# Segment sums of a graph kernel in 128x32 column tiles, with a block's own rows copied by GpSimd

## The chip, the cores and the metric

The kernel runs on one core of a Trainium2 chip. The metric is the device time of one execution in microseconds (us), as the median of several runs. Profiles are of one execution, taken by the hardware profiler. The core's engines are TensorE (PE; PEld is its weight load), VectorE (DVE), ScalarE (ACT), GpSimd (POOL) and SyncE (SP), which issues DMAs.

## The reference

Four graph layers run one after another on 12500 nodes of 64 features, each followed by a residual and a layer norm. The 212500 edges are fixed (100000 random pairs in both directions and a loop for each node). What matters here is that nearly every layer takes sums over edges:

```python
agg = jax.ops.segment_sum(x[src], dst, num_segments=n)
mean = agg / jnp.maximum(cnt, 1.0)[:, None]
```

Layer 0 projects `[h, mean]`, normalises rows and takes a batch norm; layer 1 is two such convolutions and a projection; layer 2 is a message network with edge attributes (its own stage, which the change doesn't touch); layer 3 takes means over both directions, `src` to `dst` and `dst` to `src`.

## The kernel before

**Stages.** `sort_stage` sorts the edges, once, into cells: nodes are cut into 100 blocks of 128, and a cell holds up to 32 edges (`CELL`) between a source block and a destination block. What doesn't fit goes into two spill tiles of 128 edges (`SPILLS`). Then come `cell_pass` for layer "mean", the batch norm, `cell_pass` for "sage1" and "sage2", `edge_pass`, and `cell_pass` for "bwd" and "both". The change is in `cell_pass`; its five runs are called the five passes.

**A cell pass.** The source rows lie in `k.parts3` as three bf16 parts (high, middle, low), 3 x 64 = 192 columns for each of 100 blocks, with a column of ones as the 193rd where degrees are counted (mean and bwd). A pass goes over 98 destination blocks in 14 chunks of 7 (`CT`); a loop body holds two chunks, the first body is written out ahead of the loop. For one destination block:

- SyncE loads the block's row of 3200 edge positions, broadcast to 128 partitions (L1487, `rows16`).
- VectorE (`sel`) compares it with the lane number (L1558, `hot`, 128x3200), which gives the one-hot matrices that pick source rows, and then makes 28 one-hot matrices of 128x128 (L1562, `pick`): one for the block's own rows (the loops), two for spilled edges, 25 for the 25 quads. A quad is four cells, 128 edges.
- TensorE gathers (`gather`, L1679): for each cell a product with a 128x32 piece of `hot` as weights and 192 columns of `k.parts3` moving, four cells of a quad into the four 32-row strips of `ps_rows`. 100 products to a block.
- ScalarE copies gathered rows to SBUF as bf16 (L1651, `got`), a batch of four quads (`BATCH`) at a time, from two PSUM buffers.
- TensorE sums (`segment`): full 128x128 products into `ps_sum`, accumulated: `pick` 0 with the block's own rows `mine`, read straight from `k.parts3` at an address that register arithmetic gives (L1697), `pick` 1 and 2 with the spilled rows (L1699), then `pick` 3 + q with `got` for quad q (L1701).
- VectorE (`finish`) adds the three parts (L1594; L1592 and L1593 ahead of it where degrees are counted) and scales to a mean in `both_rows` (L1605).

**Order.** On TensorE a body is, batch by batch, `gather(i, m)`, `segment(i, m - 1)`, then `work.tensor`, the dense part of the chunk before (`CellWork`): transposes of f32 rows (L1210) at batches 3 and 6 and a projection (L1228, L1235) at batch 9, in sage2 three such units at later batches too, in bwd none. A chunk has 44 batches (`CHUNK_BATCHES`), 6.25 to a block. A gather waits until VectorE has made `hot` and ScalarE has copied the batch but one before (`copied`); a segment waits for the copy of its batch and its picks. On VectorE a block is `sel(i, d)`, then `finish(i, d - 1)`, then a step of `CellWork`; the picks of block d wait for the segments of d - 2 (`segmented`), and `finish` for those of d - 1. GpSimd makes one copy a chunk: the chunk's own rows from `k.x` or `k.h` to `both_rows` for the dense part (L1538), or in bwd the means to `k.h` (L1533). `after(eng, sem, value)` is a wait that is left out where the value isn't positive.

Of the kernel before, what the change touches and what calls it, by code (L numbers as in the profile page):

```python
# [11 lines left out]
BF16 = mybir.dt.bfloat16  # L12
# [8 lines left out]
CT = 7  # L21
NCH = NT // CT
ROUND = NCH // 2
CW = CT * D
# [13 lines left out]
CELL = 32  # L38
QUAD = P // CELL
QUADS = BLOCKS // QUAD  # L40
# [4 lines left out]
SPILLS = 2  # L45
ROW = BLOCKS * CELL
PARTS = 3 * D
PITCH = PARTS + 2
OPS = 1 + SPILLS + QUADS
PAIR = 2 * CT  # L50
BATCH = 4
CHUNK_BATCHES = -(-CT * QUADS // BATCH)
BODY_BATCHES = 2 * CHUNK_BATCHES
# [866 lines left out]
def after(eng, sem, value):  # L920

    if not isinstance(value, int) or value > 0:
        eng.wait_ge(sem, value)
# [212 lines left out]
def quads_of(m):  # L1136


    half, at = divmod(m, CHUNK_BATCHES)
    return [(CT * half + n // QUADS, n % QUADS)  # L1140
            for n in range(at * BATCH, min((at + 1) * BATCH, CT * QUADS))]


def batch_of(d):


    half, j = divmod(d, CT)
    return CHUNK_BATCHES * half + (QUADS * j + QUADS - 1) // BATCH


def column(t, at, n=1):

    return t[:, bass.ds(at, n)] if not isinstance(at, int) else t[:, at:at + n]
# [262 lines left out]
def cell_pass(nc, k, table, layer):  # L1416


    counting, reverse = layer in ("mean", "bwd"), layer == "bwd"
    wide = PARTS + counting  # L1420
    with stage(nc) as (ctx, sem):
        rows_in = [sem(f"c_rows_in{b}") for b in range(2)]
        hot_ready, pick_ready = sem("c_hot_ready"), sem("c_pick_ready")
        gathered, copied, segmented, freed = (
            sem("c_gathered"), sem("c_copied"), sem("c_segmented"), sem("c_freed"))
        summed, own_ready, turned = sem("c_summed"), sem("c_own_ready"), sem("c_turned")
        step, chunk_step, columns_ready = sem("c_step"), sem("c_chunk_step"), sem("c_columns_ready")
        high_ready, middle_ready, rest_ready, low_ready = (
            sem("c_high_ready"), sem("c_middle_ready"), [sem(f"c_rest_ready{e}") for e in range(2)],
            [sem(f"c_low_ready{e}") for e in range(2)])  # L1430
        fetched, cleared, go = sem("c_fetched"), sem("c_cleared"), sem("c_go")
        work = CellWork(nc, k, ctx, sem, layer)
        ps_rows = [psum(nc, ctx, f"c_ps_rows{b}", 1024) for b in range(2)]
        ps_sum = [psum(nc, ctx, f"c_ps_sum{b}") for b in range(2)]
# [2 lines left out]
        at = [0]  # L1437

        def piece(n):
            at[0] += n  # L1440
            return words[:, at[0] - n:at[0]]
# [3 lines left out]
        start = at[0]  # L1445
        pick = [piece(OPS * P).rearrange("p (q n) -> p q n", n=P) for _ in range(2)]
        got = [piece(BATCH * (PARTS + 1)) for _ in range(4)]
# [8 lines left out]
        def corner(n):  # L1456
            where[0] += n
            return k.bench[:, where[0] - n:where[0]]
# [5 lines left out]
        spill_raw = corner(SPILLS * D)  # L1464
        spill_rest = corner(SPILLS * D)
        spill_col = corner(BLOCKS * SPILLS).rearrange("p (b h) -> p b h", h=SPILLS)
        spill_parts = corner(SPILLS * PITCH // 2).bitcast(BF16).rearrange("p (h f) -> p h f", h=SPILLS)

        cells = k.dst_rows if reverse else k.src_rows
# [2 lines left out]
        fresh = layer != "both"  # L1472
        whole = lambda c: k.parts3[:, c * CT:(c + 1) * CT, :]
        term = lambda c, n: whole(c)[:, :, n * D:(n + 1) * D]
        t3 = lambda t: t.rearrange("p (t f) -> p t f", f=D)
        spill_term = lambda n: spill_parts[:, :, n * D:(n + 1) * D]
        own = lambda e: [c for c in range(NCH) if c % 2 == e]
# [30 lines left out]
        @block.gpsimd  # L1508
        def _(pool):
            pool.memset(spill_parts[:, :, PARTS:PARTS + 1], 1.0)  # L1510
            if fresh:
                pool.memset(k.parts3[:, 0:NT, PARTS:PARTS + 1], 1.0)
                pool.memset(k.parts3[:, NT:BLOCKS, :], 0.0)
            for h in range(SPILLS):
                pool.indirect_dma_start(
                    spill_raw[:, h * D:(h + 1) * D], None, table[0:NP, :],
                    bass.IndirectOffsetOnAxis(ap=k.spill_at[:, fetch_by + h:fetch_by + h + 1], axis=0)
                ).then_inc(fetched, 16)
            split(pool, 1)
            pool.wait_ge(high_ready, chunks + 1)  # L1520
            pool.tensor_tensor(t3(spill_rest), t3(spill_raw), spill_term(0), ALU.subtract).then_inc(rest_ready[1], 1)
            pool.wait_ge(middle_ready, chunks + 1)
            pool.tensor_tensor(spill_term(2), t3(spill_rest), spill_term(1), ALU.subtract).then_inc(low_ready[1], 1)
            own_rows = both_rows[:, :, 0:D]
            mean_rows = both_rows[:, :, D:P]

            def body(i):
                for h in range(2):
                    c = 2 * i + h
                    if reverse:  # L1530
                        pool.wait_ge(summed, (c + 1) * CT)
                        pool.sem_inc(go)
                        pool.tensor_copy(t3(column(k.h, c * CW, CW)), mean_rows).then_inc(turned, 1)  # L1533
                    else:
                        after(pool, work.turned, c * (2 * work.units) - 2 * (work.units - 1))
                        pool.sem_inc(go)
                        own_from = k.h if layer in ("sage2", "both") else k.x
                        pool.tensor_copy(own_rows, t3(column(own_from, c * CW, CW))).then_inc(summed, 1)  # L1538

            body(0)  # L1540
            with pool.Fori(1, NCH // 2) as i:
                body(i)

        @block.vector
        def _(dve):
# [118 lines left out]
        @block.tensor  # L1664
        def _(pe):
            pe.wait_ge(low_ready[1], (len(own(1)) if fresh else 0) + 1)
            if fresh:
                pe.wait_ge(low_ready[0], len(own(0)))

            def gather(i, m):  # L1670
                n = i * BODY_BATCHES + m
                quads = quads_of(m)
                pe.wait_ge(hot_ready, i * PAIR + quads[-1][0] + 1)
                after(pe, copied, n - 1)
                for s, (d, q) in enumerate(quads):
                    at = s // 2 * 512 + s % 2 * wide
                    for c in range(QUAD):
                        cell = QUAD * q + c
                        mm = pe.matmul(ps_rows[m % 2][c * CELL:(c + 1) * CELL, at:at + wide],  # L1679
                                       hot[d % 2][:, cell * CELL:(cell + 1) * CELL],  # L1680
                                       k.parts3[:, cell, 0:wide], start=True, stop=True)
                mm.then_inc(gathered, 1)

            def segment(i, m):
                n = i * BODY_BATCHES + m
                quads = quads_of(m) if m >= 0 else [(d - PAIR, q) for d, q in quads_of(BODY_BATCHES - 1)]
                pe.wait_ge(copied, n + 1)
                pe.wait_ge(pick_ready, OPS * (i * PAIR + quads[-1][0]) + 1 + SPILLS + quads[-1][1] + 1)
                for s, (d, q) in enumerate(quads):
                    out = ps_sum[d % 2][:, 0:wide]  # L1690
                    if q == 0:
                        after(pe, freed, i * PAIR + d - 1)
                        pe.sem_inc(go)
                        at = i * PAIR + d
                        mine = (k.parts3[:, bass.ds(at, 1), 0:wide].rearrange("p o f -> p (o f)")
                                if not isinstance(at, int) else k.parts3[:, at, 0:wide])
                        pe.matmul(out, pick[d % 2][:, 0, :], mine, start=True, stop=False)  # L1697
                        for h in range(SPILLS):
                            pe.matmul(out, pick[d % 2][:, 1 + h, :], spill_parts[:, h, 0:wide],  # L1699
                                      start=False, stop=False)  # L1700
                    mm = pe.matmul(out, pick[d % 2][:, 1 + SPILLS + q, :], got[m % 4][:, s * wide:(s + 1) * wide],  # L1701
                                   start=False, stop=q == QUADS - 1)
                mm.then_inc(segmented, 1)

            def body(i, first=False):
                for m in range(BODY_BATCHES):
                    gather(i, m)
                    if m > 0 or not first:
                        segment(i, m - 1)
                    if m >= CHUNK_BATCHES or not first:  # L1710
                        work.tensor(pe, 2 * i + m // CHUNK_BATCHES - 1, m % CHUNK_BATCHES, both_rows, summed)

            body(0, True)
            with pe.Fori(1, NCH // 2) as i:
                body(i)
            segment(NCH // 2, -1)
            for m in range(CHUNK_BATCHES):
                work.tensor(pe, NCH - 1, m, both_rows, summed)
# [834 lines left out]
```

## Time and profile before

| | |
|---|---|
| time, median of 3 runs | 7571.95 us (7569.15 to 7574.66) |
| the profiled execution's own time | 7565.63 us |
| its span, first to last instruction | 7563.8 us |
| mean granted TensorE clock | 0.793 |
| busy: PE, PEld | 5245.1 us (69%), 3593.4 us (48%) |
| busy: DVE, ACT, POOL | 4931.1 us (65%), 2829.6 us (37%), 2960.9 us (39%) |

The page gives busy time over the whole span, in which stages with different limits follow one another: sorting up to about 1387 us, the pass mean to 2160, batch norm to 2320, sage1 to 3050, sage2 to 3900, the edge layer to 6110, bwd to 6800 and both to the end. A stage is to be read by itself. Where a timeline line has a count (x16), it merges that many instructions, and its second number is the time from the first one's start to the last one's end. Matmuls overlap, so their ends say little and their starts much.

### The profile page before, as it was taken

The numbers are of one execution on the slowest core, as the hardware profiler recorded it, in microseconds if no ns is written. First come the engines' busy times: TensorE is split into PE (matmuls) and PEld (weight loads), VectorE is DVE, ScalarE is ACT, GpSimd is POOL, SyncE is SP. The second block draws the span as 40 slices with busy tenths as digits, with TensorE's granted clock in tenths as the row PEclk, the third lists the DMA queues.
The fourth block names the chain that finished last, engine by engine and source line by source line (L and its number), as shares of the span: only waits on it lengthen the run. The fifth ranks groups of instructions, "written<-read, shape, count | busy, mean of one in ns | idle before, by whom it ended". The sixth has DMA issues, their size and how long they took to land. (4 is left out here: it accounts for less than half of the span.)

```text
span 7563.8 us, 215822 instructions
## 1 busy us (share of the span) xinstructions
PE 5245.1 (69%) x75735; PEld 3593.4 (48%) x75735; DVE 4931.1 (65%) x22363; ACT 2829.6 (37%) x3960; POOL 2960.9 (39%) x3969
## 2 busy tenths in 40 slices
PE   1444444688866999899975655555555679989888
PEld 0222222355533555565644555455555545555555
DVE  4666666888989888887762222222222279989888
ACT  0000000466645776666640000000000057766666
POOL 3999999300001000100007777777777720000000
PEclk8666666799987999899885565665666689999999
DMA  3000000222213333222222222222222223333332
GB/s 45 6 6 6 6 6 6 72 103 100 101 68 104 120 121 121 96 102 97 102 67 52 55 53 55 54 53 54 53 54 54 54 95 120 122 115 118 116 115 96
DMA packets 410225, 556.32 MB, mean 74 GB/s; under 512 B 289377, under 2 KB 292641, under 8 KB 409334
## 3 DMA queue, kind: packets, MB, share of 16 engines
q1 hardware_dynamic: 282692, 475.10, 19.3%
q0 software_dynamic: 53600, 54.86, 3.8%
q10 hardware_dynamic: 73042, 14.13, 0.9%
q8 instruction: 602, 9.86, 0.5%
q14 instruction: 289, 2.37, 0.1%
HBM read 520.42 MB, written 17.33 MB: 71 GB/s over the span
## 5 line engine op out<-in xcount | busy, mean ns | idle before, releaser
L1651 ACT CAST room<-c_ps_rows 128x768 bf16<-128x768 f32 (+1 forms) x3080 | 2462.0, 801 | 1218.2 <-PE c_ps_rows L1679 1112.4
L1562 DVE TENSOR_SCALAR room<-iota,bench 128x128 bf16<-128x128 bf16 x13720 | 2283.9, 248 | 0.2 <-issue 0.2
L1679 PE MATMUL c_ps_rows<-yw_nm,room 128*32 128x192 bf16 (+1 forms) x49000 | 1645.2, 255 | 404.6 <-DVE room L1558 306.3
L1008 POOL DMA_INDIRECT bench<-table_pre,idx x1661 | 1615.7, 973 | 597.4 <-issue 490.9
L1701 PE MATMUL c_ps_sum<-room 128*128 128x192 bf16 (+1 forms) x12250 | 1672.0, 255 | 125.9 <-ACT room L1651 11.4
L1679 PEld LDWEIGHTS c_ps_rows<-yw_nm,room 128*32 128x32 bf16 x49000 | 911.2, 97 | 927.0 <-issue 790.1
L1701 PEld LDWEIGHTS c_ps_sum<-room 128*128 128x128 bf16 x12250 | 917.7, 100 | 711.8 <-DVE room L1562 369.6
L914 DVE TENSOR_TENSOR yw_nm<-ps_attr,bench 128x512 f32<-128x512 f32 x208 | 143.8, 691 | 1481.9 <-DMA bench<-table_pre,idx 1481.9
L906 PE MATMUL ps_attr<-mats,yw_nm 64*128 64x64 f32 x3328 | 407.0, 418 | 907.5 <-DVE yw_nm L914 898.0
L906 PEld LDWEIGHTS ps_attr<-mats,yw_nm 64*128 64x128 f32 x3328 | 374.0, 320 | 970.2 <-issue 970.2
L1072 ACT ACTIVATE yw_nm<-yw_nm 128x512 f32<-128x512 f32 x208 | 131.0, 630 | 1841.4 <-DVE yw_nm L914 1841.4
L442 POOL TENSOR_TENSOR yw_nm<-yw_nm 128x104 bf16<-128x104 bf16 x1900 | 803.3, 459 | 23.5
L640 PE MATMUL s_ps_rank<-yw_nm,upper 128*128 128x416 bf16 x500 | 267.2, 534 | 751.1 <-POOLq L447 747.2
L1105 PE MATMUL ps_seg<-bench,yw_nm 128*64 128x128 f32 x3322 | 723.1, 408 | 0.0
L1105 PEld LDWEIGHTS ps_seg<-bench,yw_nm 128*64 128x64 f32 x3322 | 653.9, 220 | 24.4
L536 DVE SCALAR_TENSOR_TENSOR bench<-yw_nm,s_ps_rank 128x104 bf16<-128x104 bf16 x2000 | 374.6, 258 | 402.8 <-PE s_ps_rank L643 402.8
L1538 POOL COPY room<-h_nm 128x448 f32 (+1 forms) x28 | 16.4, 586 | 1455.8 <-PE n_ps_turn L1210 1455.8
L1538 POOL COPY room<-x_nm 128x448 f32 (+1 forms) x28 | 17.0, 607 | 1401.9 <-PE n_ps_turn L1210 1401.9
L1558 DVE TENSOR_SCALAR room<-room,lane 128x3200 bf16<-128x3200 bf16 x490 | 517.5, 1056 | 29.4 <-PE c_ps_rows L1679 12.5
L640 PEld LDWEIGHTS s_ps_rank<-yw_nm,upper 128*128 128x128 bf16 x500 | 70.0, 140 | 842.0 <-POOLq L447 764.4
L711 ACT CAST small<-s_ps_cells 104x64 bf16<-104x64 f32 x100 | 21.3, 213 | 1175.6 <-PE s_ps_src L664 694.1
L454 POOL TENSOR_TENSOR yw_nm<-yw_nm 128x1280 bf16<-128x1280 bf16 x100 | 330.1, 3301 | 42.2 <-POOL yw_nm L442 32.5
(299 smaller groups left out, 4512.9 us busy)
## 6 DMA issues: line engine op xcount, KB each, us to landing
room<-cell_src_rows SPq DMA_DIRECT2D x392, 800.0 KB, 4.2
room<-cell_dst_rows SPq DMA_DIRECT2D x98, 800.0 KB, 4.2
yw_nm<-in_attr SPq DMA_DIRECT2D x208, 256.0 KB, 2.8
bench<-table_pre,idx POOLq DMA_INDIRECT x1661
yw_nm<-room SPq DMA_DIRECT2D x100, 60.0 KB, 2.3
idx<-in_cols SPq DMA_DIRECT2D x208, 8.0 KB
first<-in_first SPq DMA_DIRECT2D x208, 0.5 KB
table_x<-x_nm SPq DMA_DIRECT2D x14, 224.0 KB, 2.4
```

Source lines behind the costliest of these rows:

```text
L442: last = pool.tensor_tensor(target, sums[b][:, t, :], hot[u][:, t, :], ALU.add)
L454: pool.tensor_tensor(value[b], slot[b].unsqueeze(2).to_broadcast([P, SPAN, 2, CELL]), span[u][:, 1:3, :].rearrange("p f t -> p t f").unsqu ...
L536: last = dve.scalar_tensor_tensor(junk[:, t_, :], hot[u][:, t_, :], 1.0, rank_bank(j)[:, at_:at_ + HOT], ALU.mult, ALU.mult, accum_out=ran ...
L640: pe.matmul(out, k.upper[:, :], hot[u][:, tiles, :], start=True, stop=False)
L906: mm = pe.matmul(ps[:, h * 512 + q * D:h * 512 + (q + 1) * D], attr[h * D:(h + 1) * D, q * P:(q + 1) * P], mat(k, "We_edge", h * D), start ...
L1008: pool.indirect_dma_start(k.gath[b][:, t, 0:D], None, table[0:NP, :], bass.IndirectOffsetOnAxis(ap=k.idx[b][:, t:t + 1], axis=0)).then_inc ...
L1105: mm = pe.matmul(ps_seg[u % 2][0:D, 0:WINDOW], rows[:, halves[t], :], k.oneh[u % 2][:, t, :], start=t == 0, stop=t == tiles_of(j, u) - 1)
L1558: dve.tensor_scalar(hot[b], rows16[b], k.lane1[:, 0:1], None, ALU.is_equal).then_inc(hot_ready, 1)
L1562: dve.tensor_scalar(pick[b][:, q, :], k.iota1[:, :], columns[:, j, q:q + 1], None, ALU.is_equal).then_inc(pick_ready, 1)
L1651: act.copy(got[m % 4][:, 0:BATCH * wide].rearrange("p (a c) -> p a c", a=2), ps_rows[m % 2][:, :].rearrange("p (a c) -> p a c", a=2)[:, :, ...
L1679: mm = pe.matmul(ps_rows[m % 2][c * CELL:(c + 1) * CELL, at:at + wide], hot[d % 2][:, cell * CELL:(cell + 1) * CELL], k.parts3[:, cell, 0: ...
L1701: mm = pe.matmul(out, pick[d % 2][:, 1 + SPILLS + q, :], got[m % 4][:, s * wide:(s + 1) * wide], start=False, stop=q == QUADS - 1)
```

## The change

The segment products are issued as four products of 128x32 each, as the gather's are: for each of the four 32-column pieces of a `pick` (`hot_of`) one product into the 32-row strip of `ps_sum` that belongs to it, with the same moving rows. 28 products of a block become 112, with as many weight loads. The moving operand `mine` no longer comes from `k.parts3` at a computed address: GpSimd copies the block's own rows (192 or 193 bf16 columns) to one of two fixed buffers, once the block two before is summed, and TensorE waits for the copy (`mine_ready`, in the place of an unused semaphore). GpSimd's copy per chunk moves into `rows(c)` and is called behind the copy for the chunk's third block (in bwd, behind that for the second block of the next chunk). GpSimd waits at the start until the low parts are ready.

```diff
--- before.py
+++ after.py
@@ -1428,7 +1428,7 @@
         high_ready, middle_ready, rest_ready, low_ready = (
             sem("c_high_ready"), sem("c_middle_ready"), [sem(f"c_rest_ready{e}") for e in range(2)],
             [sem(f"c_low_ready{e}") for e in range(2)])
-        fetched, cleared, go = sem("c_fetched"), sem("c_cleared"), sem("c_go")
+        fetched, mine_ready, go = sem("c_fetched"), sem("c_mine_ready"), sem("c_go")
         work = CellWork(nc, k, ctx, sem, layer)
         ps_rows = [psum(nc, ctx, f"c_ps_rows{b}", 1024) for b in range(2)]
         ps_sum = [psum(nc, ctx, f"c_ps_sum{b}") for b in range(2)]
@@ -1464,6 +1464,7 @@
         spill_raw = corner(SPILLS * D)
         spill_rest = corner(SPILLS * D)
         spill_col = corner(BLOCKS * SPILLS).rearrange("p (b h) -> p b h", h=SPILLS)
+        mine = [corner(PITCH // 2).bitcast(BF16) for _ in range(2)]
         spill_parts = corner(SPILLS * PITCH // 2).bitcast(BF16).rearrange("p (h f) -> p h f", h=SPILLS)
 
         cells = k.dst_rows if reverse else k.src_rows
@@ -1527,19 +1528,37 @@
             def body(i):
                 for h in range(2):
                     c = 2 * i + h
-                    if reverse:
-                        pool.wait_ge(summed, (c + 1) * CT)
+                    for d in range(h * CT, (h + 1) * CT):
+                        n = i * PAIR + d
+                        after(pool, segmented, i * BODY_BATCHES + batch_of(d - 2) + 1)
                         pool.sem_inc(go)
-                        pool.tensor_copy(t3(column(k.h, c * CW, CW)), mean_rows).then_inc(turned, 1)
-                    else:
-                        after(pool, work.turned, c * (2 * work.units) - 2 * (work.units - 1))
-                        pool.sem_inc(go)
-                        own_from = k.h if layer in ("sage2", "both") else k.x
-                        pool.tensor_copy(own_rows, t3(column(own_from, c * CW, CW))).then_inc(summed, 1)
-
+                        own_part = (k.parts3[:, bass.ds(n, 1), 0:wide].rearrange("p o f -> p (o f)")
+                                    if not isinstance(n, int) else k.parts3[:, n, 0:wide])
+                        pool.tensor_copy(mine[d % 2][:, 0:wide], own_part).then_inc(mine_ready, 1)
+                        if not reverse and d % CT == 2:
+                            rows(c)
+                        if reverse and d % CT == 1 and (h > 0 or not isinstance(i, int)):
+                            rows(c - 1)
+
+            def rows(c):
+                if reverse:
+                    pool.wait_ge(summed, (c + 1) * CT)
+                    pool.sem_inc(go)
+                    pool.tensor_copy(t3(column(k.h, c * CW, CW)), mean_rows).then_inc(turned, 1)
+                else:
+                    after(pool, work.turned, c * (2 * work.units) - 2 * (work.units - 1))
+                    pool.sem_inc(go)
+                    own_from = k.h if layer in ("sage2", "both") else k.x
+                    pool.tensor_copy(own_rows, t3(column(own_from, c * CW, CW))).then_inc(summed, 1)
+
+            if fresh:
+                pool.wait_ge(low_ready[0], len(own(0)))
+                pool.wait_ge(low_ready[1], len(own(1)) + 1)
             body(0)
             with pool.Fori(1, NCH // 2) as i:
                 body(i)
+            if reverse:
+                rows(NCH - 1)
 
         @block.vector
         def _(dve):
@@ -1667,6 +1686,10 @@
             if fresh:
                 pe.wait_ge(low_ready[0], len(own(0)))
 
+            def hot_of(d, q, c):
+
+                return pick[d % 2][:, q, c * CELL:(c + 1) * CELL]
+
             def gather(i, m):
                 n = i * BODY_BATCHES + m
                 quads = quads_of(m)
@@ -1690,16 +1713,17 @@
                     out = ps_sum[d % 2][:, 0:wide]
                     if q == 0:
                         after(pe, freed, i * PAIR + d - 1)
-                        pe.sem_inc(go)
-                        at = i * PAIR + d
-                        mine = (k.parts3[:, bass.ds(at, 1), 0:wide].rearrange("p o f -> p (o f)")
-                                if not isinstance(at, int) else k.parts3[:, at, 0:wide])
-                        pe.matmul(out, pick[d % 2][:, 0, :], mine, start=True, stop=False)
+                        pe.wait_ge(mine_ready, i * PAIR + d + 1)
+                        for c in range(QUAD):
+                            pe.matmul(out[c * CELL:(c + 1) * CELL, :], hot_of(d, 0, c), mine[d % 2][:, 0:wide],
+                                      start=True, stop=False)
                         for h in range(SPILLS):
-                            pe.matmul(out, pick[d % 2][:, 1 + h, :], spill_parts[:, h, 0:wide],
-                                      start=False, stop=False)
-                    mm = pe.matmul(out, pick[d % 2][:, 1 + SPILLS + q, :], got[m % 4][:, s * wide:(s + 1) * wide],
-                                   start=False, stop=q == QUADS - 1)
+                            for c in range(QUAD):
+                                pe.matmul(out[c * CELL:(c + 1) * CELL, :], hot_of(d, 1 + h, c),
+                                          spill_parts[:, h, 0:wide], start=False, stop=False)
+                    for c in range(QUAD):
+                        mm = pe.matmul(out[c * CELL:(c + 1) * CELL, :], hot_of(d, 1 + SPILLS + q, c),
+                                       got[m % 4][:, s * wide:(s + 1) * wide], start=False, stop=q == QUADS - 1)
                 mm.then_inc(segmented, 1)
 
             def body(i, first=False):
```

## Rows read from the trace of the kernel before

**Rows 1.** The page: its head, and TensorE's and VectorE's busy tenths in 40 slices.

```profile
span 7563.8 us, 215822 instructions
...
PE   1444444688866999899975655555555679989888
...
DVE  4666666888989888887762222222222279989888
```

**Rows 2.** Stretches: length, then busy PE, PEld, DVE, ACT, POOL (x count); clock; DMA.

```profile
1512.70:2095.00 582.30, 493.53 (x9229) 309.66 (x9227) 521.30 (x2581) 363.12 (x473) 5.75 (x10) 0.92 0.28 101
2429.50:2938.90 509.40, 471.04 (x9228) 297.20 (x9228) 442.89 (x2220) 359.56 (x463) 5.85 (x10) 0.97 0.35 121
3178.00:3783.80 605.80, 564.51 (x9688) 363.47 (x9691) 487.51 (x2320) 376.85 (x521) 5.62 (x10) 0.92 0.29 101
6213.60:6698.30 484.70, 442.41 (x8972) 271.50 (x8964) 449.37 (x2410) 353.74 (x442) 8.91 (x10) 0.98 0.33 122
6903.90:7436.10 532.20, 476.22 (x9234) 301.16 (x9230) 475.38 (x2301) 360.96 (x473) 5.76 (x10) 0.97 0.34 115
```

**Rows 3.** VectorE's waits, same stretches and order: us in total, times, longest.

```profile
DVE bench L1592 <- PE c_ps_sum L1701: 21.5, 12, 2.6
...
DVE bench L1594 <- PE c_ps_sum L1701: 40.5, 24, 3.9
...
DVE bench L1594 <- PE c_ps_sum L1701: 92.2, 39, 4.3
...
DVE bench L1592 <- PE c_ps_sum L1701: 7.4, 16, 1.7
...
DVE bench L1594 <- PE c_ps_sum L1701: 33.1, 15, 5.8
```

**Rows 4.** Timeline, pass both: start, us, engine, line, operation, xcount [idle before <-releaser].

```profile
6952.30 0.29 PEld L1679 LDWEIGHTS c_ps_rows<-yw_nm,room 128*32 128x32 bf16 x16 [0.16 <-issue]
...
6952.74 0.50 PE L1701 MATMUL c_ps_sum<-room 128*128 128x192 bf16 x4
...
6952.86 1.68 ACT L1651 CAST room<-c_ps_rows 128x768 bf16<-128x768 f32 x2 [0.25 <-PE c_ps_rows L1679]
...
6953.18 0.51 PE L1679 MATMUL c_ps_rows<-yw_nm,room 128*32 128x192 bf16 x16
...
6953.78 0.28 PEld L1701 LDWEIGHTS c_ps_sum<-room 128*128 128x128 bf16 x4 [0.32 <-DVE room L1562]
...
6954.23 0.51 PE L1679 MATMUL c_ps_rows<-yw_nm,room 128*32 128x192 bf16 x16
```

**Rows 5.** Timeline: two full products in a row, and the next block's own rows.

```profile
6955.72 0.34 PE L1701 MATMUL c_ps_sum<-room 128*128 128x192 bf16 x2
...
6956.00 0.25 PE L1697 MATMUL c_ps_sum<-yw_nm,room 128*128 x1
```

**Rows 6.** Timeline: a gather of 12 tiled products.

```profile
6960.38 0.43 PE L1679 MATMUL c_ps_rows<-yw_nm,room 128*32 128x192 bf16 x12
```

**Rows 7.** Timeline: full segment products, then full transposes.

```profile
6965.18 0.28 PEld L1701 LDWEIGHTS c_ps_sum<-room 128*128 128x128 bf16 x4 [0.31 <-issue]
...
6965.47 0.42 PEld L1210 LDWEIGHTS n_ps_turn<-ident,room 128*128 128x128 f32 x4
```

**Rows 8.** Timeline: VectorE's 28 comparisons of three blocks.

```profile
6952.32 4.64 DVE L1562 TENSOR_SCALAR room<-iota,bench 128x128 bf16<-128x128 bf16 x28
...
6959.03 4.64 DVE L1562 TENSOR_SCALAR room<-iota,bench 128x128 bf16<-128x128 bf16 x28
...
6965.52 5.01 DVE L1562 TENSOR_SCALAR room<-iota,bench 128x128 bf16<-128x128 bf16 x28
```

**Rows 9.** Timeline: GpSimd's copy of a chunk's rows.

```profile
6969.92 0.56 POOL L1538 COPY room<-h_nm 128x448 f32 x1 [54.40 <-PE n_ps_turn L1210]
```

**Rows 10.** VectorE's comparisons by line, ns min/median/max: L1562 in 6960:6972, L1558 in 6200:6700.

```profile
L1562 DVE TENSOR_SCALAR room<-iota,bench x51: 244/247/622, 6959.8 to 6969.9; 128x128 bf16<-128x128 bf16 x51
...
L1558 DVE TENSOR_SCALAR room<-room,lane x73: 1045/1052/1450, 6200.0 to 6698.3; 128x3200 bf16<-128x3200 bf16 x73
```

## The prediction

> **What bounds the kernel now.** The profile's head and its 40 slices come first [rows 1]: five cell passes (slices 9 to 20 and 34 to 40, but for the short batch norm stage in 12 and 13) have TensorE and VectorE at 7 to 9 tenths together, so neither share alone says which one matters. The change touches only these passes. I cut ten chunks (70 blocks) out of the middle of each pass, in the order mean, sage1, sage2, bwd, both [rows 2], and read in the same stretches who VectorE waited for [rows 3]. A chunk now takes 58.2, 50.9, 60.6, 48.5 and 53.2 us; VectorE is busy for 52.1, 44.3, 48.8, 44.9 and 47.5 us of it. Its wait at the end of a block (`finish`, L1592 or L1594, for the segment sum) is 21.5, 40.5, 92.2, 7.4 and 33.1 us in ten chunks. So VectorE is almost the bound in bwd, nearly so in mean, TensorE's path holds it up in sage2, and sage1 and both stand between.
>
> What sets TensorE's path shows in the timeline [rows 4]. A gather batch (16 products on 128x32 tiles) starts at 6952.30, a segment batch (4 products on the full array) at 6952.74, the next gather at 6953.18: 0.44 us each. The work in each is four steps of about 0.08 us (2 full products in a row span 0.34 and 4 span 0.50 [rows 4, 5]; 12 tiled products span 0.43 [rows 6] and 16 span 0.51), so 0.32 us of the 0.44 is streaming and 0.12 a gap. The gap stands where the form changes. From the full segment product to the full transpose there is none: loads start at 6965.18, run 0.28, and the transposes' loads follow at 6965.47 [rows 7]. Then every second segment waits longer: gather at 6953.18, end after 0.51, ScalarE's two copies from 6952.86 to 6954.54, segment at 6953.78, gather again at 6954.23. The loop gather, copy (0.84, half of 1.68), segment, gather returns after 1.93 us for two batches (6952.30 to 6954.23), while ScalarE's copies alone need 1.68.
>
> **TensorE, forms.** Removed: 28 full products per block; added: 112 tiled ones. The trace has no tiled segment product. Its nearest row is the gather: four 32-column products side by side advance at the pace of one full one, 0.08 us [rows 4, 6], loads included. Hence 28 steps of 0.08 stay 28 steps of 0.08, and all of the gain is in gaps. In the loop above only the gap behind the segment (segment start to next gather) lies on the path, since the one ahead of it is hidden by the wait for ScalarE: 1.93 - 0.12 = 1.81 us for two batches. A chunk has 44 batches, 22 pairs: 22 x 0.12 = 2.6 us. The ends: nothing, if ScalarE or picks already cover it, and 1.93 - 1.68 = 0.25 per pair (5.5 us) if the loop falls to ScalarE's own pace.
>
> The Trainium skill ("TensorEngine Tiling (Array Packing)", Key Properties) states that changing the tiling mode drains TensorE; by that rule, the trace agrees at 0.12 us a change. A rule that speaks against the edit: the same page (Performance Considerations) says that column tiling disables Fast Weight Load, and "TensorE: Matmul & The Clock Gate" (LDWEIGHTS) gives columns/1.2 ns for a load. My estimate from these pages is 4 x 26.7 = 107 ns of loads for a step, were they in line, so 28 x 27 = 0.75 us more a block and a loss; the gather's row, 16 such loads in 0.29 us [rows 4], says that they are not in line.
>
> Transposes and projections of the chunk before (`CellWork`) are full products. Behind a segment they now meet a change of form: 3 places in a chunk (two turns, one product), 9 in sage2, none in bwd. Each costs 0.1 us: -0.3, and -0.8 in sage2. All else about them stays.
>
> **TensorE, own rows.** The register arithmetic for the address of `mine` goes. Here it left a gap (L1701 x2 at 6955.72, L1697 at 6956.00, 0.28 for two steps of 0.08 [rows 5]), 0.12 that may be hidden where TensorE waits for picks anyway; halfway between 0.12 and 0, 0.06, gives 7 x 0.06 = 0.4 us a chunk. The new wait for `mine_ready` takes the place of a semaphore increment. Behind it stand this block's segment and the next gather; but the copy can start when block d-2 is summed, a whole block (6.7 us: two blocks' 28 comparisons begin at 6952.32 and 6959.03 [rows 8]) ahead, against well under 2 us for a copy. Free, unless that lead vanishes.
>
> TensorE's path per chunk thus gains 2.6 + 0.4 = 3.0, less the new changes: 2.7 in sage1, 2.2 in sage2.
>
> **What is late next.** VectorE. Its instructions are untouched, so a pass cannot gain more than its waits in `finish`: 2.15 (mean), 4.05, 9.2, 0.75 (bwd), 3.3 us a chunk. Taken with TensorE's 2.7 to 3.0, the gains before any new cost are mean 2.15, sage1 2.7, sage2 2.2, bwd 0.75, both 3.3 minus little: 11.1 us over five passes, x 14 chunks = 155 us.
>
> **GpSimd's copies.** 490 copies of 128x192 (193 when counting) bf16. The nearest row is its copy of 128x448 f32: 0.56 us [rows 9]. Beside it a VectorE comparison of 128x128 that takes 0.247 took 0.622, and the 28 of that block took 5.01 us instead of 4.64 [rows 8, 10]: 0.37 us of VectorE for one copy. A 128x3200 comparison met by one takes 1.450 instead of 1.052 [rows 10]: 0.40. By elements the new copy costs VectorE 0.37 x 192/448 = 0.16 us; the ends are 0 (it falls where VectorE reads PSUM or waits) and 0.37 (the loss does not shrink with the size). I take 0.16, since both stretches follow the copy's data rather than the comparison's length. When block d-2 is summed in a pass that VectorE bounds, it is in the 28 comparisons of block d-1, so every copy meets one; in sage1 and sage2, TensorE's path leaves VectorE 1.35 and 7 us a chunk to absorb it in. Cost: 7 x 0.16 = 1.1 us a chunk in mean, bwd and both, 3 x 14 x 1.1 = 48 us. GpSimd's row copies are moved behind the copy for d = 2 (in bwd, d = 1 of the next chunk); their readers come a chunk later (in bwd `finish` of the block begun just before, with a comparison block of over 5 us ahead of it): nothing.
>
> Beside this the Trainium skill's rule is harsher ("SBUF — State Buffer", Who interferes with whom): between GpSimd and a VectorE operation in a 2-port mode, whoever issues first holds the shared port pair for its whole instruction. By it and the row of 0.56 us, a copy would cost its full 0.24 us, not 0.16; the trace's 0.37 lost beside 0.56 lies below that.
>
> Not priced: TensorE's instruction count grows (by 490 blocks x 84 products x 2 = 82,000, with the loads), which could matter if fetching fell behind; no stretch of the tiled gather shows it, 16 loads of a batch run in 0.29 us [rows 4]. The granted clock is 0.92 to 0.98 in the five stretches [rows 2]; the streaming per chunk is equal and the period shorter, so I leave it.
>
> **Sum.** Per chunk: mean 2.15 - 1.1 = 1.0; sage1 2.7; sage2 2.2; bwd 0.75 - 1.1 = -0.4; both 3.3 - 1.1 = 2.2; together 7.7, x 14 = 108 us. The profiled execution took 7565.6 us (span 7563.8, 1.8 around it), 6.4 below the median 7572.0 of the timed runs; 7572 - 108 = 7464 us.
>
> **Rivals.**
> - *The path falls to ScalarE's pace, and copies cost nothing.* Then a chunk gains 2.15, 4.05, 5.5 + 0.4 - 0.8 = 5.1, 0.75 and 3.3: 15.4 x 14 = 215 us, 7357 us. For it: VectorE mostly sits in PSUM reads or waits when a block is summed if TensorE stays late. Against: the chain through gather and copy is longer than 1.68.
> - *The lock holds for the whole copy* (0.56 x 192/448 = 0.24): the three bound passes give 6.2 - 5.0, sage1 4.05 - 1.7 = 2.4, sage2 2.2: 5.8 x 14 = 81 us, 7491 us; at 0.37 a copy, 6.2 - 7.8 + 1.5 + 2.2 = 2.1 x 14, 7543 us.
> - *Slower: GpSimd's copies give back more than the gaps.* The place is VectorE's comparisons in mean, bwd, both and sage1. The gain is used up when (6.2 + 4.05 + 2.2) = 28 p, at p = 0.44 us a copy. If a copy costs as much as the longest comparison met by one, 0.62 us: 12.45 - 17.4 = -4.9 x 14, 69 us slower, 7641 us. For: the 0.40 row is near the point. Against: those copies carry over twice the elements.
> - *The tiles don't run side by side*, as four products share one moving operand, unlike in the gather: 28 x 3 x 0.08 = 6.7 us a block, 490 blocks, 3300 us slower, about 10,860 us. Against: the gather's loads and products differ in nothing else.
>
> **Chances.** Forecast (7400 to 7510, the lock at 0.24 with it) 0.60; ScalarE's pace 0.17; a copy at 0.3 to 0.4 with some gain left 0.08, half of it within 0.2%; slower by copies 0.09; tiles in line 0.03; a cost that cancels the gain 0.03. Leaving the last ones and the copies' loss out, the range is 7362 to 7550. Within 0.2% (15 us, about what a measurement tells from no change): 0.07; faster 0.81; slower 0.12.
>
> **What would show it.** Right: segment products at four in 0.08 us; no gap between gather and segment forms; 1.81 us for two batches; waits in `finish` near 0 in mean, bwd and both; comparisons of about 0.41 us, one to a block. Wrong: a step above 0.09 us; comparisons over 0.6 us beside a copy; TensorE waiting for GpSimd ahead of a block's own rows; `finish` waits that stay, which would mean that the projections, not the gaps, hold VectorE up.

## The result, and the profile after

The changed kernel takes 8154.7 us (median of 4 runs, 8130.1 to 8171.7), the kernel before on the same chip 7570.6. The ratio is 1.0775 (95% interval 1.0757 to 1.0794): 584 us slower, where 108 us faster was forecast. It lies outside the range, on the side that the prediction gave 0.12.

The page's head, its busy tenths, and the queue that brings instructions, of the changed kernel (beside [rows 1]):

```profile
span 8168.8 us, 299507 instructions
...
PE   1444443777737777678875555565555576667777
...
DVE  4666666887787767777752222222222577778777
...
q8 instruction: 933, 15.29, 0.8%
```

Both engines lost share in the five passes, and nowhere else. The last line of the kernel before is

```profile
q8 instruction: 602, 9.86, 0.5%
```

331 packets more for 82,320 more products and loads on TensorE is one packet for 249 of them, 16.4 KB each.

Ten chunks of each pass, at the same blocks as in [rows 2] (columns: length, busy PE, PEld, DVE, ACT, POOL; clock; DMA share; GB/s):

```profile
1520.80:2158.30 637.50, 463.43 (x15070) 374.25 (x15070) 525.15 (x2580) 350.38 (x471) 30.50 (x80) 0.90 0.26 94
2529.60:3154.70 625.10, 450.76 (x15146) 358.08 (x15146) 446.83 (x2221) 348.46 (x463) 29.64 (x80) 0.93 0.29 100
3421.20:4093.00 671.80, 544.59 (x15536) 420.74 (x15535) 494.43 (x2321) 368.20 (x520) 30.15 (x80) 0.90 0.27 92
6564.80:7180.90 616.10, 431.77 (x14964) 355.04 (x14963) 453.63 (x2410) 343.99 (x444) 38.55 (x80) 0.90 0.27 97
7424.10:8028.70 604.60, 448.85 (x15170) 354.53 (x15158) 482.01 (x2300) 350.04 (x474) 30.45 (x80) 0.94 0.30 103
```

A chunk takes 63.8, 62.5, 67.2, 61.6 and 60.5 us where it took 58.2, 50.9, 60.6, 48.5 and 53.2. VectorE is busy for hardly more (0.4 to 0.7 us a chunk); it waits. Its waits in `finish`, same stretches (beside [rows 3]):

```profile
DVE bench L1611 <- PE c_ps_sum L1725: 73.3, 31, 5.5
...
DVE bench L1613 <- PE c_ps_sum L1725: 152.9, 59, 6.3
...
DVE bench L1613 <- PE c_ps_sum L1725: 151.3, 44, 9.5
...
DVE bench L1611 <- PE c_ps_sum L1725: 134.5, 53, 4.9
...
DVE bench L1613 <- PE c_ps_sum L1725: 98.8, 41, 5.2
```

Together 610.8 us, before 194.7: 416 us more in 50 of 70 chunks, beside 26 us more of busy VectorE. Scaled by 70/50 the waits alone give 582 us, about the whole 584 (an estimate: with the busy time it comes to 618, so the chunks left out lost somewhat less). So TensorE became late. Over the whole execution it often waits, by the table of waits of the changed kernel, for nothing that the profile shows, which the table calls "issue":

```profile
PE c_ps_rows L1702 <- issue: 431.0, 294, 6.0
PE c_ps_rows L1702 <- DVE room L1577: 291.3, 45, 100.4
PE c_ps_sum L1725 <- issue: 230.6, 193, 3.5
PE c_ps_sum L1725 <- ACT room L1670: 159.0, 556, 1.4
...
PE c_ps_sum L1718 <- issue: 23.2, 20, 3.3
PE c_ps_sum L1722 <- issue: 9.1, 8, 1.9
```

The four "issue" rows come to 694 us. The same rows of the kernel before hold 102 us (its L1697 has 0.2 us):

```profile
PE c_ps_rows L1679 <- issue: 96.0, 35, 5.6
...
PE c_ps_sum L1701 <- issue: 5.3, 8, 1.1
```

That is 592 us more. Of the 96.0, 91 us are 25 waits of a loop body's first product, behind the loop's jump; these are 106 us after, so nearly all of what is new lies elsewhere. The changed kernel's timeline tells what kind of wait that is. First a stretch that runs as forecast, then one with the new wait:

```profile
7501.03 0.51 PE L1702 MATMUL c_ps_rows<-yw_nm,room 128*32 128x192 bf16 x16
...
7501.37 0.51 PE L1725 MATMUL c_ps_sum<-room 128*32 128x192 bf16 x16
7501.60 1.50 ACT L1670 CAST room<-c_ps_rows 128x768 bf16<-128x768 f32 x2 [3.04 <-PE c_ps_rows L1702]
...
7501.71 0.50 PE L1702 MATMUL c_ps_rows<-yw_nm,room 128*32 128x192 bf16 x16
...
7502.52 0.51 PE L1725 MATMUL c_ps_sum<-room 128*32 128x192 bf16 x16 [0.31 <-ACT room L1670]
...
7502.86 0.51 PE L1702 MATMUL c_ps_rows<-yw_nm,room 128*32 128x192 bf16 x16
...
7507.73 0.42 PE L1702 MATMUL c_ps_rows<-yw_nm,room 128*32 128x192 bf16 x11
...
7508.63 0.34 PE L1702 MATMUL c_ps_rows<-yw_nm,room 128*32 128x192 bf16 x5 [0.48 <-issue]
```

From 7501.03 batches follow at 0.34 us, four steps of 0.08 with no gap where the forms met before (0.44, [rows 4]), and two batches come round in 1.83 us (7501.03 to 7502.86). But the gather at 7507.73 stops behind its 11th product and goes on at 7508.63. Within a batch no instruction waits for a semaphore, and all 16 products have the same operands at hand. What arrives late is the instruction itself. The DMA view of the changed kernel, cut to 7506.2 to 7506.4, holds one packet of the instruction queue (queue, packets, MB, share of 16 engines' span in the window):

```profile
q8 instruction: 1, 0.02, 29.6%
```

It starts at 7506.3, and TensorE goes on 2.3 us later. That is the pattern: by the trace's records of matmuls and DMA packets there are 245 stops of over 0.3 us inside a gather batch, 353 us together (from the start of the product ahead to the start of the one behind), and they end 2.37 us (median; 2.23 and 2.71 at the tenth and ninetieth percentile) after the start of the last instruction packet. The kernel before has 14 such stops, with 8.9 us, and they end at 2.38. One lies in the very pass that [rows 4] is from; its timeline has

```profile
6916.61 0.51 PE L1679 MATMUL c_ps_rows<-yw_nm,room 128*32 128x192 bf16 x15
6917.99 0.09 PEld L1679 LDWEIGHTS c_ps_rows<-yw_nm,room 128*32 128x32 bf16 x1 [1.10 <-issue]
```

so the mechanism could be seen before the change.

### The profile page after: what moved, and what is told of

The parts are those of the page before. It is cut to its first block and busy times, and to the rows that moved or that the text cites. A ratio compares the mean times of both kernels' runs of the same rounds, so it can differ in the third digit from the quotient of the medians.

```text
span 8168.8 us, 299507 instructions
## 1 busy us (share of the span) xinstructions
PE 5073.0 (62%) x116895; PEld 4015.7 (49%) x116895; DVE 4959.3 (61%) x22363; ACT 2752.8 (34%) x3960; POOL 3152.8 (39%) x4459
## 3 DMA queue, kind: packets, MB, share of 16 engines
q14 instruction: 290, 2.38, 0.1%
## 5 line engine op out<-in xcount | busy, mean ns | idle before, releaser
L1670 ACT CAST room<-c_ps_rows 128x768 bf16<-128x768 f32 (+1 forms) x3080 | 2387.9, 802 | 1889.7 <-PE c_ps_rows L1702 1874.1
L1702 PE MATMUL c_ps_rows<-yw_nm,room 128*32 128x192 bf16 (+1 forms) x49000 | 1795.6, 262 | 726.0 <-issue 431.0
L1725 PE MATMUL c_ps_sum<-room 128*32 128x192 bf16 (+1 forms) x49000 | 1863.6, 263 | 537.6 <-issue 230.6
L1537 POOL COPY bench<-yw_nm 128x192 bf16 (+3 forms) x490 | 177.0, 362 | 4032.8 <-PE c_ps_sum L1725 4030.1
L1702 PEld LDWEIGHTS c_ps_rows<-yw_nm,room 128*32 128x32 bf16 x49000 | 1219.4, 103 | 843.7 <-issue 739.5
L1725 PEld LDWEIGHTS c_ps_sum<-room 128*32 128x32 bf16 x49000 | 1120.0, 102 | 943.9 <-issue 484.8
L1613 DVE TENSOR_REDUCE bench<-c_ps_sum 128x64 f32<-128x192 f32 x490 | 171.6, 350 | 550.5 <-PE c_ps_sum L1725 550.0
```

Of the source, the lines that this page charges most:

```text
L1670: act.copy(got[m % 4][:, 0:BATCH * wide].rearrange("p (a c) -> p a c", a=2), ps_rows[m % 2][:, :].rearrange("p (a c) -> p a c", a=2)[:, :, ...
L1725: mm = pe.matmul(out[c * CELL:(c + 1) * CELL, :], hot_of(d, 1 + SPILLS + q, c), got[m % 4][:, s * wide:(s + 1) * wide], start=False, stop= ...
```

## The experiments

The instruction theory says that TensorE waits for its own instructions, since 212 pairs of load and product stand where a block had 128. Its rivals are GpSimd's copies (the port, or TensorE's wait for them) and the tiled segment product itself.

**Each part alone.** `copies_alone` puts the full products back into the changed kernel:

```diff
-                        for c in range(QUAD):
-                            pe.matmul(out[c * CELL:(c + 1) * CELL, :], hot_of(d, 0, c), mine[d % 2][:, 0:wide],
-                                      start=True, stop=False)
+                        pe.matmul(out, pick[d % 2][:, 0, :], mine[d % 2][:, 0:wide], start=True, stop=False)
...
+                    mm = pe.matmul(out, pick[d % 2][:, 1 + SPILLS + q, :], got[m % 4][:, s * wide:(s + 1) * wide],
+                                   start=False, stop=q == QUADS - 1)
```

> The changed kernel with its segment products full again (28 to a block), GpSimd's copies kept. Instruction theory (TensorE waits for its own instructions, 212 product and load pairs to a block where 128 stood): 128 pairs again, so no such loss; GpSimd's copies take back some VectorE time, 7540 to 7620 us. GpSimd theory (the copies, by the shared port or by TensorE's wait for them, made it slower): 8100 us or more. Product theory (a tiled segment product is slow in the array): 7540 to 7620 us.

Measured: 7638.5 us, ratio 1.003 (1.0017 to 1.0042). The kernel before took 7612.3 us beside it, 40 us more than the expected times count from, so the ratio is what to read, here and in the series of `tiles_alone`, `after_gather2` and `pairs`. GpSimd's copies are out as the cause, and they don't gain. Its page has, over the whole execution:

```profile
L1581 DVE TENSOR_SCALAR room<-iota,bench 128x128 bf16<-128x128 bf16 x13720 | 2323.3, 250 | 0.1
L1537 POOL COPY bench<-yw_nm 128x192 bf16 (+3 forms) x490 | 182.9, 374 | 3458.6 <-PE c_ps_sum L1721 3455.8 <-DVE yw_nm L1505 2.8
```

A copy takes 0.37 us, and the 128x128 comparisons are busy for 2323.3 us where they had 2283.9: 39 us, 0.08 for each copy. By the records of the single instructions 348 of the 490 copies meet a comparison and lengthen it by 0.13 us (median), and the 28 of a block with a copy inside take 4.76 us where they take 4.64 without; the other copies fall beside something else.

`tiles_alone` is the kernel before with tiled segment products and

```diff
-                        pe.matmul(out, pick[d % 2][:, 0, :], mine, start=True, stop=False)
+                        for c in range(QUAD):
+                            pe.matmul(out[c * CELL:(c + 1) * CELL, :], hot_of(d, 0, c), k.parts3[:, 0, 0:wide],
+                                      start=True, stop=False)
```

> The kernel before with tiled segment products and no copy by GpSimd; the block's own rows are left out, every block adds those of block 0 instead, at a fixed address. Instruction theory: all of the loss is here, 8080 to 8160 us. GpSimd theory: 7400 to 7500 us, the gaps between the forms gone and nothing to pay. Product theory: 8080 to 8160 us.

Measured: 8112.0 us, ratio 1.0663 (1.0631 to 1.0694). With the copies' 0.3% this makes up 6.9 of the 7.75%: the parts nearly add up, and the loss is the tiles'.

**Fewer instructions, the same steps.** Three kernels leave gather products out of a quad. The four run side by side, so the steps of a block stay (a quad still takes 0.08 us in all three).

```diff
-                    for c in range(QUAD):
+                    for c in range(2):
                         cell = QUAD * q + c
...
```

> The changed kernel with two of a quad's four gather products left out (50 instead of 100 to a block; PSUM is cleared once so that ScalarE's copies read something). Streaming steps stay 25 for the gather and 28 for the segment, pairs fall from 212 to 162. Instruction theory: over half of the loss goes, 7500 to 7800 us, and waits inside a gather batch become rare. Product theory, in which segment products cost the time: still 8050 to 8170 us. GpSimd theory: the same, 8050 to 8170 us.

> The changed kernel with three of a quad's four gather products left out (25 instead of 100 to a block): 137 pairs, nearly the 128 of before, same 53 steps of streaming, tiled segment products kept. Instruction theory, with the loss in a line from 128 to 212 pairs (7 us of the total for each pair): 63 us of loss left, and the copies' 23, 7650 to 7760 us. If tiled segment products cost time by themselves: 7900 us or more.

> The kernel before with two of a quad's four gather products left out: 78 pairs to a block. Instruction theory: the kernel before hardly waits for instructions, so taking them away gives little, 7520 to 7620 us. If the number of products itself is what costs (a fixed price for each, whether or not instructions are late): 50 pairs x 7 us = 350 us less, about 7260 us.

| kernel | pairs a block | ratio (95% interval) | TensorE's "issue" rows in the passes |
|---|---|---|---|
| before, two of four | 78 | 1.0026 (1.0016 to 1.0035) | 122 us |
| before | 128 | 1 | 102 us |
| changed, one of four | 137 | 1.0049 (1.0032 to 1.0066) | 205 us |
| changed, two of four | 162 | 1.0276 (1.0245 to 1.0306) | 393 us |
| changed | 212 | 1.0775 (1.0757 to 1.0794) | 694 us |

The tiled segment products are the same in the last three, and 7.3% of loss goes with gather products that weren't slow. So it isn't the segment product; it is the number of instructions. `after_gather2` loses well under half of what the changed kernel loses, as expected, though its 7829.6 us stand above the expected range. Below 128 nothing more is gained: the loss sets in somewhere between 128 and 162 pairs. `after_gather1` came out under its range (7602.4 us against 7650 to 7760). Its waits for instructions are 103 us longer than before's and the copies cost 23; it is only 38 us slower, so by the difference the gaps were worth some 88 us, an argument and no measurement of its own.

**More instructions in the kernel before.** `before_more` adds, ahead of each gather product, one of a single column that the real one overwrites:

```diff
+                        pe.matmul(ps_rows[m % 2][c * CELL:(c + 1) * CELL, at:at + 1],
+                                  hot[d % 2][:, cell * CELL:(cell + 1) * CELL],
+                                  k.parts3[:, cell, 0:1], start=True, stop=True)
                         mm = pe.matmul(ps_rows[m % 2][c * CELL:(c + 1) * CELL, at:at + wide],
```

> The kernel before, with a gather product of one column ahead of each real one, overwritten by it: 228 pairs to a block, segment products full, form gaps as before. Instruction theory: waits inside gather batches that end some 2.4 us after an instruction load starts, and slower by 500 to 900 us. If extra instructions cost only their streaming (one column, 4 side by side): 7600 to 7750 us.

Measured: 8152.3 us, ratio 1.0771 (1.0754 to 1.0789), with full segment products and no copy. Its timeline:

```profile
7502.39 0.19 PE L1679 MATMUL c_ps_rows<-yw_nm,room 128*32 128x1 bf16 x4
7502.42 0.26 PE L1682 MATMUL c_ps_rows<-yw_nm,room 128*32 128x192 bf16 x3
...
7502.94 0.24 PE L1682 MATMUL c_ps_rows<-yw_nm,room 128*32 128x192 bf16 x1 [0.27 <-issue]
```

Again a stop among four products of one quad; these stops end 2.40 us (median) after an instruction packet's start. It is no clean measure of size: a gather step of this kernel takes 0.11 us instead of 0.08 (quads at 7500.15, 7500.25, 7500.36, 7500.47), and two batches come round in 2.05 us (7500.11 to 7502.16) instead of 1.93, up to 0.12 x 22 pairs of batches x 70 chunks = 185 us of its 589. Its "issue" rows grew by 287 us, half of the 592 of the changed kernel. So it shows that more instructions alone bring the stops, and not how much of the 589 us is theirs.

**Why they are late.** `after_small_rows` keeps the instructions and takes away most of the DMA traffic:

```diff
-                sp.dma_start(rows16[b], row.to_broadcast([P, ROW])).then_inc(rows_in[b], 16)
+                sp.dma_start(rows16[b][:, 0:CELL], row[:, 0:CELL].to_broadcast([P, CELL])).then_inc(rows_in[b], 16)
...
```

> The changed kernel with its row loads cut from 3200 to 32 columns (the rest cleared once), which takes most of the DMA traffic of the passes away and leaves TensorE's instructions as they are. If an instruction load is late because it queues behind the row loads: most of the loss goes, 7650 to 7850 us. If its time from start to use (2.4 us) is its own: 8050 to 8200 us.

> The kernel before with row loads of 32 instead of 3200 columns, the control for the changed kernel with small rows (358 us gained there). If the gain there came from instructions arriving sooner, this kernel, which seldom waits for them, gains little: 7500 to 7570 us. If the row loads themselves held the passes up: as much here, about 7200 us.

The changed kernel falls to 7797.6 us, ratio 1.0307 (1.0289 to 1.0324); the control, the same edit in the kernel before, to 0.997 (0.9958 to 0.9981). So 1.0775 - 1.0307 = 4.7% goes with the traffic in the one kernel and 0.3% in the other: the row loads don't hold the passes up by themselves; the changed kernel's "issue" rows fall by 307 us with them. The first of the two expectations came out, and it tells where the delay sits: ahead of the packet's start. The time from its start to the end of a stop stays, as the second had it (median 2.43 us against 2.37). What goes is stops that begin before the packet has started: 42 of the changed kernel's 245, with 124 us of the 353, and none of the 221 with small rows, which hold 204 us. In all 42 the queue of the row loads had packets under way in the last 0.2 us ahead of the instruction packet; of all instruction packets in the passes 39% have that. So the packet seems to wait for its DMA engine behind row packets; that step is argued from these times, as the records show no queueing. A loss of 3.1% stays without the traffic, 0.3 of it the copies'. In the stops that are left TensorE starts its last product 1.0 to 1.9 us (tenth to ninetieth percentile) behind a packet's start and goes on at 2.4: at 212 pairs a block what it has doesn't last that long.

**The gaps by themselves.** `pairs` takes half of the form changes out of the kernel before, with not one instruction more:

```diff
-                for m in range(BODY_BATCHES):
-                    gather(i, m)
-                    if m > 0 or not first:
-                        segment(i, m - 1)
+                for m in range(0, BODY_BATCHES, 2):
+                    gather(i, m)
+                    gather(i, m + 1)
+                    for n in (m - 2, m - 1):
+                        if n >= 0 or not first:
+                            segment(i, n)
...
```

> The kernel before, its TensorE order changed from gather, segment, gather, segment to two gathers, two segments. Half of the changes between tiled and full form go with no instruction added. If the gaps are worth what the prediction gave them and only the instructions spoiled the change: loop at ScalarE's pace (1.68 to 1.8 us for two batches instead of 1.93), 7380 to 7500 us. If the gaps were never on the path: 7560 to 7600 us.

> Two gathers, then two segments, a second time and in more rounds, beside its variant with the projection in parts: 0.5 to 0.9% faster than before, 7500 to 7530 us where before takes 7564.

Ratios 0.9933 (0.9908 to 0.9957) and, in a second series, 0.9925 (0.9911 to 0.994): 0.7% faster than before, and the fastest version found. By its ratio `pairs` stands at about 7521 us, between its two expected ranges: the gaps were on the path, and worth less than was thought. Two batches come round in 1.79 us (gathers at 7001.71 and 7003.50 of its timeline). In the second one's profile TensorE waits much more for VectorE's `hot`, and VectorE still waits in `finish`:

```profile
PE c_ps_rows L1679 <- DVE room L1558: 669.9, 303, 100.6
...
DVE bench L1594 <- PE c_ps_sum L1701: 196.4, 125, 6.8
...
DVE bench L1592 <- PE c_ps_sum L1701: 29.1, 30, 2.0
```

Before, these were 306.3 (43 times), 225.6 and 47.6 us. TensorE has time to spare, 364 us more of it, and only 48 us of VectorE's waits go. By block, in the passes both and sage1, nearly all of them sit in the first three and the tenth of a loop body's fourteen calls of `finish`. The third and the tenth are about where the projection of the chunk before is. `pairs_split` divides that lump:

```diff
-        if at == 9:
-            self.multiply(pe, c, 0)
+        if at in (8, 9, 10):
+            self.multiply(pe, c, 0, at - 8)
...
```

> Two gathers, then two segments, and the projection of the chunk before in three parts at three batches (bias and 1 product, 3, 3) instead of one lump. If what is left of VectorE's waits in finish comes from the projection's lump on TensorE (they sit in the second and third block of a chunk): 50 to 100 us less than the undivided one, about 7450 us. If it comes from TensorE's total work or the fetch behind the loop's jump: no change, 7500 to 7530 us.

Measured: 7539.3 us, ratio 0.9944 (0.993 to 0.9957), no better than undivided. The length of the lump is not what makes VectorE wait; what does stays open. The first two of the four places lie right behind the loop's jump. There TensorE waits in the kernel before for its first product, once in each body; the row of ten chunks (five bodies) of the pass both is

```profile
PE c_ps_rows L1679 <- issue: 14.7, 5, 3.6
```

In all five passes that is 25 times, 3.5 us each (median). No run takes the jump away, so its share in VectorE's waits isn't shown.

## Why the prediction was wrong

- **The step that failed** is "Not priced: TensorE's instruction count grows (by ... 82,000), which could matter if fetching fell behind; no stretch of the tiled gather shows it". The gather was a poor witness. A batch of 16 loads in 0.29 us is a burst, followed by 0.44 us in which a segment batch needs 4; what matters is the pairs over the time of a packet. A block used 128 pairs in 6.7 us, and instruction packets started 6.3 us apart in the passes (median). The changed kernel wants 212 pairs in less; its packets start 4.5 us apart (median, one in ten 3.7 or less), and one serves 2.2 to 2.7 us after its start. TensorE's waits for "issue" grew by 592 us. The term that was put at nothing, with what follows from it, is nearly all of the loss: 7.3 points of the 7.75 go when the pairs fall back to 137.
- **The slower side had the wrong mechanism.** Its rival was GpSimd's port lock, from 0.44 us of VectorE a copy. The copies cost 0.3% in all. A copy that met a comparison cost it 0.13 us (median), near the forecast 0.16; what the prediction had wrong is that every copy meets one (348 of 490 do), so that the average is 0.08. The copy was longer than forecast, 0.37 and not 0.24. By the rule of the Trainium skill ("SBUF — State Buffer", Who interferes with whom) the engine that comes second stands still until the other's instruction ends, so a comparison could lose up to the whole copy; the 0.13 us beside a copy of 0.36 say that both went on.
- **Tiled segment products** stream as forecast, 4 side by side in 0.08 us. The rival with tiles in line is out. That column tiling disables Fast Weight Load is stated by the Trainium skill ("TensorEngine Tiling (Array Packing)") under Restrictions, not under the heading that the prediction gives; in this case it costs nothing that shows.
- **The gap at a change of form** was read rightly, and it went (batches at 0.34 us, a loop of 1.83 us against the 1.81 forecast). Its worth was set too high: 155 us, where `pairs`, which takes out half of the changes and brings the loop to 1.79 us, gains 50 to 57. The step behind that size took VectorE's waits in `finish` to vanish as TensorE gets faster; most stay when TensorE has 364 us to spare. The part that stays open is why. The sum has two slips of its own: TensorE's 2.7 us a chunk bound the pass both too, and not 3.3, which makes the 155 us 147; and 3 x 14 x 1.1 is 46, not 48. And the 1.68 us that it took for ScalarE's own pace hold a pause: two copies run in 1.50 us at 7501.60.
- **TensorE's wait for the copy** (`mine_ready`) is no cost, as said: 6.1 us in all. What the register arithmetic was worth isn't shown: no run changes it alone.
- **The clock** was left alone in the sum, and it did change: 0.90 to 0.94 in the five stretches after, 0.92 to 0.98 before. By the trace's records of the granted clock TensorE stood at the lower of its two levels (1.2 and 2.4 GHz) for 401 us of the passes before, for 753 after and for 452 with small rows. In one such stretch of the changed kernel (granted clock 0.50 from 7511 to 7514), after TensorE had stood still for 1.52 us, batches follow at 0.64 us and not at 0.34:

```profile
7511.49 0.86 PE L1725 MATMUL c_ps_sum<-room 128*32 128x192 bf16 x16
7512.13 0.86 PE L1702 MATMUL c_ps_rows<-yw_nm,room 128*32 128x192 bf16 x16
```

So the 352 us more at the lower level may cost up to half, 176 us, an estimate and an upper bound, as not all of it lies on the path. The clock may be an effect of the stops. No run separates it, neither in the 584 us nor in the 4.7% of the small rows.

On instructions the Trainium skill ("Runtime: NRT & Kernel Launch", Instruction fetch mechanics) states that they come in blocks of 256 by DMA while the present one runs, and that this is hidden since dispatch is slower than the fill. The first half agrees with 249 instructions a packet. The second doesn't hold in this kernel: with 212 pairs a block, 245 stops inside gather batches. A warning could have been worked out beforehand from the trace alone: packets 6.3 us apart x 128/212 = 3.8 us, with 2.4 of them gone from start to use in the 14 stops of before. That is an estimate of how little room was left; it doesn't give the loss.

## What to carry to other kernels

Where an edit multiplies TensorE's instructions for the same streaming, count the pairs over the time in which they are used, beside the spacing of instruction packets and the time that those take, and look for stops inside a batch with "issue" as releaser: 14 of them were in the trace before. Column tiles that are put in for a uniform form alone, as here, quadruple the instructions of the products and gain the gap only. Reordering work so that the form changes less often got the gain (0.7%) with no instruction added.

## What was unexpected of the hardware

- TensorE's instructions arrive in DMA packets of 16.4 KB, and TensorE resumes 2.2 to 2.7 us after the start of one; the packet itself takes 0.96 us (median).
- These packets are held up by ordinary loads: of the changed kernel's loss 4.7 points (of 7.75) go with row loads that were on nobody's path; in the kernel before the same edit gains 0.3%. That the packets queue behind the loads is argued, and part may be the clock.
- A copy by GpSimd of 0.36 us lengthened a comparison that it met by 0.13 us (median), a smaller share than the 0.37 for 0.56 of the copy in [rows 8, 9], and neither stood still for the whole of the other.
- The first product behind a loop's jump waits some 3.5 us for its instruction (25 times, 91 us in the kernel before).
